# Gated attention: the queries of each half-step's third tile leave PSUM through ScalarE in place of VectorE

## The diff under test

The copy of the queries of a half-step's tile 2 goes from VectorE to ScalarE, ahead of that tile's keys. The semaphore that counts VectorE's copies now counts one for each half-step, and the waits on it change with that.

```diff
@@ project (TensorE)
                     pe.wait_ge(s["tk_copied"], n - 1)
-                    if i % 2 == 0:
-                        pe.wait_ge(s["tq_copied"], n // 2)
+                    if i == 2:
+                        pe.wait_ge(s["tq_copied"], h + 1)
@@ scores (TensorE)
-                    pe.wait_ge(s["tq_copied"], 2 * u + 2)
+                    pe.wait_ge(s["tq_copied"], u + 1)
                     pe.wait_ge(s["tk_copied"], 4 * u + 4)
@@ keys (ScalarE)
-                if i % 2:
+                if i > 0:
 
                     nc.scalar.activation(qT[:, 2 * t:2 * t + 2].rearrange("p b h s -> p h b s"),
-                                         ps[:, PROJ + 2, :].rearrange("p (h b s) -> p h b s", h=2 * HPG, b=2),
+                                         ps[:, PROJ + 2 * (i % 2), :].rearrange("p (h b s) -> p h b s", h=2 * HPG, b=2),
@@ step (VectorE)
                 if is_unit(h - 2):
                     add_outputs(h - 2, 0)
                     add_outputs(h - 2, 1)
-                if here:
-                    queries(h, 2)
                 if ahead and h % 2 == 0:
                     sum_weights(g + 1, 1)
```

## The computation

```python
ln_out = _ln(hidden_states, ln_w, ln_b)
q  = _ln(_fp8_linear(ln_out, wq,  ...).reshape(b, s, g, hpg, d), qln_w, qln_b)    # 16 heads of 128
k  = _ln(_fp8_linear(ln_out, wk,  ...).reshape(b, s, g, d), kln_w, kln_b)         # 8 groups
v  = _fp8_linear(ln_out, wv, ...)
core = _gqa(q, k, v)                                # softmax(q k / sqrt(d)) v
qx = _ln(_fp8_linear(ln_out, wqx, ...), qxln_w, qxln_b)
kx, vx = split(cond @ w_kv_x)                       # kx is normalised too
xout = _gqa(qx, kx, vx)
out = einsum(_div_clamp_fp8(concat([core, xout]), proj_smooth), wproj) * scales
```

## Baseline

| | us |
|---|---|
| median of 3 executions | 910.57 (910.30 to 912.99) |
| the profiled execution's own time | 912.29 |
| its span in the trace | 910.2 |
| PE busy over the span | 823.5 (90%) |
| DVE busy | 702.3 (77%) |
| ACT busy | 532.2 (58%) |
| POOL busy | 336.4 (37%) |

### Profiler output for the unedited kernel

How to read it: one execution, slowest core, us unless ns; L and a number is a source line. 1 busy time by engine, 2 the same in 40 slices (tenths; PEclk the granted TensorE clock), 3 DMA queues, 4 the chain that set the end, 5 groups by cost and what they waited for, 6 DMA issues and landing times. The chain is left out here.

```text
span 910.2 us, 16736 instructions
## 1 busy us (share of the span) xinstructions
PE 823.5 (90%) x6132; PEld 662.6 (73%) x6132; DVE 702.3 (77%) x1061; ACT 532.2 (58%) x1516; POOL 336.4 (37%) x477
## 2 busy tenths in 40 slices
PE   1588999999999999976999999998999997999997
PEld 1477888888888888863778888886655554888886
DVE  7897999999999998797564555557898895665643
ACT  5767877877788777723543333334677774333332
POOL 1234444444444444414333332212285543122410
PEclk9979999999999999989999999999999998999999
DMA  4101010101010100007223333221000001112001
GB/s 166 47 2 70 2 70 2 71 1 71 1 71 2 71 1 25 2 1 271 52 99 117 104 121 111 79 70 46 27 1 2 2 1 69 35 36 69 0 1 47
DMA packets 13707, 46.30 MB, mean 51 GB/s; under 512 B 1952, under 2 KB 5376, under 8 KB 11328
## 3 DMA queue, kind: packets, MB, share of 16 engines
q1 hardware_dynamic: 13488, 45.27, 14.6%
q10 hardware_dynamic: 144, 0.03, 0.0%
HBM read 44.12 MB, written 1.18 MB: 50 GB/s over the span
## 5 line engine op out<-in xcount | busy, mean ns | idle before, releaser
L423 ACT ACTIVATE square<-ps 128x128 bf16<-128x128 f32 x384 | 101.7, 302 | 7.6 <-PE ps L242 6.2
L1361 POOL TENSOR_TENSOR moe_w_lo<-moe_w_all,moe_w_hi 128x384 fp32r<-128x384 f32 x48 | 56.2, 1203 | 121.8 <-ACT moe_w_hi L1471 121.8
L242 PE MATMUL ps<-wt_hi,xq 128*128 128x512 f32 (+1 forms) x256 | 88.0, 362 | 10.7 <-DVE wt_lo L654 10.7
L579 POOL TENSOR_TENSOR rstd<-rstd,half_neg 128x6 f32<-128x6 f32 x64 | 93.4, 1459 | 5.0
L584 POOL TENSOR_TENSOR probs<-probs,total 128x512 f32<-128x512 f32 x32 | 44.7, 1398 | 127.2 <-DVE total L700 127.2
L423 ACT ACTIVATION_READ_ACCUMULATOR square<-ps 128x1 f32 x384 | 87.6, 233 | 0.0
L1980 ACT ACTIVATE ca_probs<-ps 128x512 f32<-128x512 f32 x128 | 69.5, 595 | 28.1 <-PE ps L1894 26.9
L1487 ACT CAST moe_in_hi<-moe_inner 128x512 fp32r<-128x512 f32 x48 | 29.8, 621 | 93.5 <-DVE moe_inner L1568 93.5
L242 PE MATMUL ps<-wt_lo,xq 128*128 128x512 f32 (+1 forms) x256 | 83.4, 347 | 0.0
L1400 PE MATMUL ps<-moe_hT_hi,moe_w_hi 128*128 128x512 f32 x192 | 75.8, 395 | 5.0 <-POOL moe_w_lo L1361 4.4
L2065 DVE TENSOR_REDUCE context_mx<-ps 128x4 f32<-128x1024 f32 x64 | 75.9, 1211 | 2.2 <-PE ps L1863 2.1
(11 more groups left out here) (240 smaller groups left out, 2405.9 us busy)
## 6 DMA issues: line engine op xcount, KB each, us to landing
moe_w_all<-in_experts SPq DMA_DIRECT2D x8, 1152.0 KB, 5.9
w_in<-in_wt SPq DMA_DIRECT2D x8, 1024.0 KB, 5.7
moe_shares<-route_rows SPq DMA_DIRECT2D x14, 384.0 KB, 3.7
wp_in<-in_wp SPq DMA_DIRECT2D x8, 512.0 KB, 3.5
moe_shares<-route_rows SPq DMA_DIRECT2D x14, 256.0 KB, 3.9
ffn_codes<-in_codes SPq DMA_DIRECT2D x8, 384.0 KB, 3.2
ffn_w_scales<-in_code_scales SPq DMA_DIRECT2D x8, 384.0 KB, 3.8
moe_shares<-route_rows SPq DMA_DIRECT2D x14, 128.0 KB, 3.6
```

The lines of the kernel that those rows point to most:

```text
L242: last = mm(ps[:, first + bank, col:col + width], left[:, c, tokens], w[:, c, wcol:wcol + width], start=(j == 0), stop=(j == len(steps) - 1))
L423: last = nc.scalar.activation(square[:, i % 2, j, :], ps[:, bank, (j % 4) * P:(j % 4) * P + P], ACT.Square, scale=float(HD) ** -0.5, accum ...
L579: nc.gpsimd.tensor_tensor(rstd[:, i % 2, :], rstd[:, i % 2, :], k.half_neg[:, 0:6], ALU.pow).then_inc(s["rstd_ready"], 1)
L1361: last = nc.gpsimd.tensor_tensor(w_lo[:, b, cols], w_all[:, b, cols], w_hi[:, b, cols].bitcast(F32), ALU.subtract)
```

## Expected

The prediction took VectorE to set the pace in the steady gated attention. A gain of 0.35 us in each of 16 half-steps, 5.6 us in all, gave 905.0 us, with a range of 899.5 to 910.0 us.

## Timing with the edit

Slower: a run takes 0.56% more time than it did.

The changed kernel takes 915.55 us (median of 14 executions) against 911.61 us for the kernel before beside it (14): the ratio is 1.0056, with a 95% interval of 1.0036 to 1.0077. It is slower by 4 us; 905.0 us was forecast. One of the 14 executions of the changed kernel (930.63 us) was in a slower state with a lower granted clock of TensorE, and the ratio leaves it out.

The account below looks back on a forecast made before the run.

Parts of the forecast that it names:

- VectorE paces the stage: Steady part of the gated attention: VectorE sets the pace, busy 49.08 of 50 us against 37.93 for ScalarE.
- the 21.7 us that was counted from 23 copies in 250 us: Length of an attention half-step before the change, from VectorE's query copies at two to a half-step.
- The rounding would end earlier: VectorE's context rounding: GpSimd's scaling of probabilities is released by totals 0.7 us earlier, so the rounding ends earlier.
- the 0.7 us at that point: At the end of VectorE's context rounding: the time by which the totals releasing GpSimd's scaling come earlier.
- the next normalisation keeps 0.6 us or near nothing: Behind the rounding: about 0.6 us kept where reciprocal roots are ready, near nothing where ScalarE's squares come last.
- 0.35 us gained per half-step: Gain taken for each of 16 attention half-steps, 5.6 us in all.
- The way to the other side: Attention: ScalarE's later take delays normalisation 0.78 us in a third of half-steps, 4.2 us, 914.8 us; slower at 0.06.

Follow-up runs that it names:

- the split subtraction: The changed kernel with the last subtraction of the first context half's rounding issued as two halves: 918.34 us, ratio 1.0087 to the kernel before.

## Afterwards

### Why the prediction was wrong

The main cause of the outcome: with the copy gone, VectorE starts the last subtraction of the context's rounding 0.7 us or more earlier against ScalarE's work, and in three of four half-steps that is 0.1 us ahead of GpSimd's reciprocal root for the first tile of the next half-step. The root is then held until the subtraction has ended: it takes 2.31 us in place of 1.38 to 1.77 us, the normalisation behind it starts 0.30 us later in the mean, TensorE waits for it 0.25 us longer, and a half-step takes 22.38 us against 22.12 us. Over twelve half-steps in a row this is 3.0 us of the 4.0 us that the attention lost. Two runs show it most directly. With the 0.8 us of VectorE put back as useless work, and ScalarE still doing the copy, the half-step is back at 22.13 us. With 0.26 us of useless work put just ahead of that subtraction, so that the root starts first, the root takes 1.32 us, the half-step 21.79 us, and the kernel 910.06 us, faster than the kernel before (912.45 us beside it).

The rest of the 4.0 us is a smaller gain ahead of the twelve half-steps (0.7 us) and a loss of 1.7 us behind them. In that last stretch 1.0 to 1.1 us goes with ScalarE's added copy, as the runs with and without it say; by which wait stays open.

- **VectorE paces the stage, by its busy share (49.08 of 50 us).** Right before the change, but not as a licence to subtract. Part of the busy time was waiting inside instructions: the first step of the rounding was 810 ns in the mean and fell to 465 ns. Once 0.8 us was gone, VectorE had waits for ScalarE and for roots (8.5 and 9.7 us in 250 us), where it had had 0.4 and 0.0 us. The half-step was 22.12 us and not the 21.7 us that was counted from 23 copies in 250 us; nothing hangs on that.
- **The rounding would end earlier, since the probabilities' scaling on GpSimd comes earlier.** Right: the scaling started 0.7 us earlier against the additions of the outputs (the work of VectorE just ahead of the removed copy), and the last subtraction ended 0.7 us earlier against them in the half-step shown (8.04 to 7.32 us).
- **Of the 0.7 us at that point, the next normalisation keeps 0.6 us or near nothing.** This is the step that failed. It had a gain or zero as its outcomes and none below zero, as it took the root's length as given. The roots did come last, and were themselves lengthened by the subtraction that had come earlier. In place of 0.35 us gained per half-step, 0.26 us was lost: at 16 half-steps 4.2 us more, where 3.9 us were measured, in place of 5.6 us less.
- **The way to the other side: ScalarE's later take of the context delays squares, roots and normalisation by 0.78 us in a third of the half-steps, 914.8 us.** The direction came true and the mechanism, in the main, did not; that 914.8 us lies near the 915.55 us is luck. In one traced half-step the take started 2.69 us behind the start of the additions before (249.79 to 252.48) and after (252.19 to 254.88); in another of the four it moved by 0.6 us (2.80 to 3.40). With the copy left to nobody the kernel still took 22.34 us per half-step, so ScalarE's added work is worth 0.04 us of the 0.26 us; only in the last stretch of the attention did it go with 1 us.
- **What the rows before could have told.** The prediction read that one VectorE instruction stretched until a GpSimd instruction had ended (1.27 us against 0.39 us). The hold works in the other direction too, and the trace before had it: the root's shortest length is 1.32 us, its mean was 1451 ns, and one that started just behind that same subtraction, outside the steady part, took 2.31 us (366.09 us). Moving one engine by 0.7 us against the other needed a look at what would then stand beside each GpSimd instruction on the path. The Trainium skill, SBUF — State Buffer, "Who interferes with whom", says that the order of issue decides which of the two engines is blocked; for the root the runs agree, as a shift of 0.2 us that turned the order was worth 1 us of it (2.31 against 1.32 us), but the subtraction that then started second was not blocked (1.21 us).

What stays open is how much of the pause's gain in the attention could be kept in the whole time. That hangs on the granted clock in the mixture of experts.

### What to carry to other kernels

Before work is taken off the busiest engine, list the instructions of other engines on the path that would then run beside different neighbours. In these traces VectorE and GpSimd held one another (a root 2.31 us in place of 1.32, a VectorE step 1.27 us in place of 0.43), and a shift of 0.7 us turned a saving of 0.8 us for each half-step into a loss of 0.26 us. Where the moved engine only meets an old wait earlier, as VectorE met ScalarE's take here, its saving is gone, and only its side effects are left. If such a collision is found, move the long instruction behind the short one on the path, or cut it in two; here even a pause of 0.26 us paid.

### What the runs showed of the hardware

- A GpSimd root of 6 elements for each partition (1.32 us when nothing holds it) that starts while VectorE is in an instruction of the context's rounding ends 1.17 to 1.19 us after that instruction has ended: after additions and subtractions with two SBUF inputs, of 0.69 us and 1.22 us, and after 16-bit steps with one, of 0.43 us (277.92 and 279.10 us in the kernel before). The next subtraction, which starts while the root is under way, is not held: the full-length one takes 1.21 to 1.23 us from 100 to 350 us in all traces. The Trainium skill, SBUF — State Buffer, "Who interferes with whom", has the first comer keep the ports for its whole instruction and the other fully blocked; for this small root the measurement differs, and it decides.
- The opposite case is held: the first step of the rounding on VectorE, 16-bit with one SBUF input, took 1.12 us beside GpSimd's scaling of the probabilities (128x512) and ended 0.28 us after it, and 0.43 us where the scaling ended 0.12 us behind its start.
- TensorE's granted clock fell in the middle of the mixture of experts, some 240 us behind the attention, in the profiled executions of the two kernels with the shortest attention (the split subtraction and the pause). With the split it was 0.50 in one window of 20 us (1.2 GHz of 2.4), with TensorE busy 16.55 of the 20 us before; it stayed at 1.00 in the kernel before, with 16.05 us busy in that window, and in the one in which nobody copies, with 16.56 us. With the split subtraction it cost more than the attention had gained. A shorter attention is not needed for a low clock: with VectorE's time put back, and an attention as long as before (last scaling at 395.04 us against 395.55 us), two of four executions took 926.83 and 929.67 us at a mean clock of 0.956. No run here isolates why.
